# Attention of a fused transformer layer: the order of score, row-maximum and value matmuls changed from batches of two units to phases of four

## The diff under test

The 24 score units of a step are taken in six phases of four. In a phase TensorE issues the scores of four units with a row maximum ahead of each, the remaining maxima, and then the values of the same four units. In the half with eight key tiles the order of the tiles is 0, 4, 1, 5, 2, 6, 3, 7. The maxima of a step are spread 4, 6, 6, 5, 6, 5 over six phases. The shifts are transposed at the start of the last phase of a step, ahead of its scores, and maximum units 0 to 3 of the next set stand in that same phase; ScalarE copies the high part after the exponentials of the phase's first unit, VectorE makes the low part after its first maximum. The first output projection is placed by units instead of batches.

```diff
-SCORE_UNITS = [(pair, qc, j) for pair in range(2) for qc in range(2) for j in range(4 * qc + 4)]
+KEY_ORDER = [(0, 1, 2, 3), (0, 4, 1, 5, 2, 6, 3, 7)]
+SCORE_UNITS = [(pair, qc, j) for pair in range(2) for qc in range(2) for j in KEY_ORDER[qc]]
-BATCHES = NS // 2
+TOGETHER = 4
+PHASES = NS // TOGETHER
-SHIFT_AHEAD = 3
-MAX_PER_BATCH = [1, 2, 3, 3, 3, 3, 3, 3, 3, 3, 3, 2]
+SHIFT_AHEAD = 1
+MAX_PER_PHASE = [4, 6, 6, 5, 6, 5]
...
-INVERT_AT = 5
+INVERT_AT = 3
-SHIFT_AT = {it * BATCHES - SHIFT_AHEAD: it for it in range(1, STEPS)}
+SHIFT_AT = {it * PHASES - SHIFT_AHEAD: it for it in range(1, STEPS)}
-PROJ_AT = [2, 3, 4, 5]
+PROJ_AT = [4, 6, 8, 10]
...
-                    if v % 2 == 0 and it * BATCHES + v // 2 in SHIFT_AT:
-                        shift_rows(SHIFT_AT[it * BATCHES + v // 2])
+                    if v % TOGETHER == 0 and it * PHASES + v // TOGETHER in SHIFT_AT:
+                        shift_rows(SHIFT_AT[it * PHASES + v // TOGETHER])
...
-            for g in range((STEPS - 1) * BATCHES):
-                if g % BATCHES == INVERT_AT and g > BATCHES:
-                    invert_sums(g // BATCHES - 1)
-                for it, u in MAX_AT[g]:
+            for g in range((STEPS - 1) * PHASES):
+                if g % PHASES == INVERT_AT and g > PHASES:
+                    invert_sums(g // PHASES - 1)
+                for n, (it, u) in enumerate(MAX_AT[g]):
+                    if n == SHIFT_CLEAR and g in SHIFT_AT:
+                        shift_low(SHIFT_AT[g])
                     row_max(it, u)
                     if u == NM - 1:
                         shifts(it)
-                if g in SHIFT_AT:
+                if g in SHIFT_AT and len(MAX_AT[g]) <= SHIFT_CLEAR:
                     shift_low(SHIFT_AT[g])
...
-            def pe_batch(g):
-                it, b = divmod(g, BATCHES)
+            def pe_phase(g):
+                it, f = divmod(g, PHASES)
                 units = MAX_AT[g]
-                if it == STEPS - 1 and b in PROJ_AT:
-                    project_first(PROJ_AT.index(b))
-                for at in units[0:1]:
-                    max_scores(*at)
-                if b == 0:
+                if f == 0:
                     pe.wait_ge(b_rows, 32 * (it + 1))
                     pe.wait_ge(b_rows_init, max(1, min(it, 3)))
-                scores_of(it, 2 * b)
-                for at in units[1:2]:
-                    max_scores(*at)
-                scores_of(it, 2 * b + 1)
                 if g in SHIFT_AT:
                     transpose_shifts(SHIFT_AT[g])
-                for at in units[2:]:
+                for n in range(TOGETHER):
+                    v = TOGETHER * f + n
+                    for at in units[n:n + 1]:
+                        max_scores(*at)
+                    scores_of(it, v)
+                    if it == STEPS - 1 and v in PROJ_AT:
+                        project_first(PROJ_AT.index(v))
+                for at in units[TOGETHER:]:
                     max_scores(*at)
-                if b == 1:
+                if f == 0:
                     pe.wait_ge(b_vin[it % 2], 32 * (it // 2 + 1))
                     pe.wait_ge(b_init, 1)
-                if g:
-                    of, last = divmod(g - 1, BATCHES)
-                    for v in (2 * last, 2 * last + 1):
-                        values_of(of, v)
+                for n in range(TOGETHER):
+                    values_of(it, TOGETHER * f + n)
...
-            for g in range(STEPS * BATCHES):
-                pe_batch(g)
-            for v in (NS - 2, NS - 1):
-                values_of(STEPS - 1, v)
+            for g in range(STEPS * PHASES):
+                pe_phase(g)
```

More of the change, by code:

```diff
@@ L110, in link @@
         eng.wait_ge(self.sem, self.count)
-SCORE_UNITS = [(pair, qc, j) for pair in range(2) for qc in range(2) for j in range(4 * qc + 4)]
+KEY_ORDER = [(0, 1, 2, 3), (0, 4, 1, 5, 2, 6, 3, 7)]
+SCORE_UNITS = [(pair, qc, j) for pair in range(2) for qc in range(2) for j in KEY_ORDER[qc]]
 MAX_UNITS = [(h, i) for h in range(4) for k in range(QT // 2) for i in (QT - 1 - k, QT // 2 - 1 - k)]
 NS, NM = len(SCORE_UNITS), len(MAX_UNITS)
-BATCHES = NS // 2
+TOGETHER = 4
+PHASES = NS // TOGETHER
 EARLY = 3
-SHIFT_AHEAD = 3
-MAX_PER_BATCH = [1, 2, 3, 3, 3, 3, 3, 3, 3, 3, 3, 2]
+SHIFT_AHEAD = 1
+MAX_PER_PHASE = [4, 6, 6, 5, 6, 5]
 def spread_maxima():
-    at = [[] for _ in range(STEPS * BATCHES)]
+    at = [[] for _ in range(STEPS * PHASES)]
     for it in range(1, STEPS):
-        end = it * BATCHES - SHIFT_AHEAD
-        first, u, counts = end - BATCHES, 0, MAX_PER_BATCH
+        end = it * PHASES - SHIFT_AHEAD
+        first, u, counts = end - PHASES, 0, MAX_PER_PHASE
         if it == 1:
```

## The program it belongs to

```python
x = x + layernorm(attention(layernorm(x)))
x = x + layernorm(experts(layernorm(x)))

def attention(h):                      # per head, head size 32
    scores = q @ k.T / 32
    scores = where(causal, scores + slope * (key_pos - query_pos), lowest)
    attn = softmax(scores)             # needs the row maximum over the keys
    return (attn @ v) @ w_proj + b_proj
```

## Where the time went without the edit

| | |
|---|---|
| median of three runs | 837.04 us |
| span of the profiled execution | 835.3 us |
| TensorE busy (matmul) | 762.8 us, 91% |
| VectorE, ScalarE, GpSimd busy | 476.3, 381.3, 242.9 us |
| `row_max`, L1203 | 256 of them (8 forms), 776 ns mean without the reading of the accumulator |
| `exps`, L1007 | 384 of them, 583 ns mean |
| attention steps | from about 190 us to about 515 us of the span |
| window 300 to 325 us | TensorE 24.68, VectorE 16.18, ScalarE 15.37, GpSimd 9.11 us busy; granted clock 1.00 |
| window 325 to 350 us | TensorE 24.85, VectorE 16.05, ScalarE 15.78, GpSimd 10.48 us busy; granted clock 1.00 |
| copy of the high part of the shifts, L1015 | at 297.0 and at 338.3 us, one for each step |

### Profiler output for the unedited kernel

How to read it: one execution, slowest core, us unless ns; L and a number is a source line. 1 busy time by engine, 2 the same in 40 slices (tenths; PEclk the granted TensorE clock), 3 DMA queues, 4 the chain that set the end, 5 groups by cost and what they waited for, 6 DMA issues and landing times. The chain is left out here.

```text
span 835.3 us, 13914 instructions
## 1 busy us (share of the span) xinstructions
PE 762.8 (91%) x4674; PEld 488.2 (58%) x4674; DVE 476.3 (57%) x1161; ACT 381.3 (46%) x714; POOL 242.9 (29%) x203
## 2 busy tenths in 40 slices
PE   3999999989999999999899997999995959999975
PEld 3878777745555555555455443475663747777643
DVE  5634447856665666666566126376866416644176
ACT  5211221026666666656465638346465534444011
POOL 6000031362324343434333012033533630000571
PEclk9999999969999999999999999999998879999988
DMA  9644776570445788888972144343533239994374
GB/s 322 243 172 163 263 240 196 183 178 6 106 95 106 145 167 150 166 153 178 247 141 69 27 135 115 123 151 124 202 142 145 76 79 226 310 213 103 95 248 186
DMA packets 108257, 133.44 MB, mean 160 GB/s; under 512 B 51296, under 2 KB 70368, under 8 KB 107168
## 3 DMA queue, kind: packets, MB, share of 16 engines
q1 hardware_dynamic: 86208, 106.84, 45.0%
q0 software_dynamic: 15728, 19.73, 11.4%
q10 hardware_dynamic: 6256, 6.03, 2.1%
HBM read 84.53 MB, written 50.59 MB: 162 GB/s over the span
## 5 line engine op out<-in xcount | busy, mean ns | idle before, releaser
L1203 DVE CUSTOM_DVE_ANT_0 ps<-ps,alibi 128x1024 f32<-128x1024 f32 (+7 forms) x256 | 191.7, 776 | 110.3 <-PE ps L1611 83.6
L1007 ACT ACTIVATE probs<-ps,key_bias 128x512 f32<-128x512 f32 (+3 forms) x384 | 193.7, 583 | 130.5 <-PE ps L1687 89.1
L857 POOL TENSOR_SCALAR alibi<-rel_b,slp 128x1024 f32<-128x1024 f32 x32 | 91.1, 2847 | 260.1 <-DVE rowmax L1203 174.6
L1703 PE MATMUL ps<-probs,ones 128*32 128x512 f32 (+3 forms) x768 | 147.1, 504 | 0.0
L1703 PE MATMUL ps<-probs,v_st 128*32 128x512 f32 (+3 forms) x672 | 127.7, 501 | 0.2 <-ACT raw L1027 0.2
L1611 PE MATMUL ps<-k_st,q_st 96*128 96x512 f32 (+3 forms) x288 | 98.4, 396 | 5.1 <-DVE rowmax L1203 4.5
L1680 PE MATMUL ps<-q_st,k_st 98*128 98x512 f32 (+3 forms) x288 | 79.3, 362 | 4.8 <-ACT probs L1007 4.1
L1611 PEld LDWEIGHTS ps<-k_st,q_st 96*128 96x128 f32 x288 | 47.4, 189 | 52.8 <-DVE rowmax L1203 34.6
L1821 PE MATMUL ps<-xsT,w13r 128*128 128x256 bf16 (+1 forms) x552 | 66.2, 277 | 9.5 <-DMA xsT<-rows_by_expert 9.5
L1821 PEld LDWEIGHTS ps<-xsT,w13r 128*128 (+1 forms) x552 | 57.0, 107 | 20.9 <-issue 10.8
L1703 PEld LDWEIGHTS ps<-probs,v_st 128*32 128x32 f32 x672 | 33.9, 110 | 59.3 <-issue 26.7
(11 more groups left out here) (186 smaller groups left out, 1315.6 us busy)
## 6 DMA issues: line engine op xcount, KB each, us to landing
qk_split<-qk_out SPq DMA_DIRECT2D x32, 512.0 KB, 3.3
q_st<-qk_split SPq DMA_DIRECT2D x36, 256.0 KB, 4.3
k_st<-qk_split SPq DMA_DIRECT2D x36, 256.0 KB, 6.5
results_by_tile<-ro ACTq DMA_DIRECT2D x23, 256.0 KB, 3.6
w13r<-in_w POOLq DMA_DIRECT2D x16, 352.0 KB, 8.1
x_a<-in_x SPq DMA_DIRECT2D x4, 1024.0 KB, 5.9
v_rows<-v_out SPq DMA_DIRECT2D x16, 256.0 KB, 2.0
attended<-raw SPq DMA_DIRECT2D x16, 256.0 KB, 5.1
```

The lines of the kernel that those rows point to most:

```text
L857: pool.tensor_scalar(alibi[h % 2][:, :], rel_b[:, :], slp[:, it % GROUPS, h:h + 1], None, ALU.mult).then_inc(b_alibi, 1)
L1007: act.activation(probs[:, v % 4, e, 0:width], ps[:, score_bank(v, e), 0:width], ACT.Exp, bias=key_bias[it % 2][:, 2 * pair + e, j - 4 * qc ...
L1203: dve.tensor_tensor_reduce(scores, scores, alibi[h % 2][:, S - width:S], 1.0, -3e38, ALU.add, ALU.max, rowmax[:, h, i:i + 1]).then_inc(b_m ...
L1703: last = pe.matmul(ps[row:row + HD, VALUE_BANK, q0 - CH * qc:CH], lhsT, probs[:, v % 4, e, 0:width], start=j == 0, stop=j == 4 * qc + 3, t ...
```

## On the chip

The kernel now needs 2.3% more time.

| | before | after |
|---|---|---|
| median of the runs | 836.96 us (4 runs) | 856.08 us (854.91 to 858.45, 4 runs) |
| ratio to before | | 1.023, 95% interval 1.0211 to 1.0248 |
| span of the profiled execution | 835.3 us | 853.1 us |
| mean granted clock of TensorE | 0.966 | 0.966 |

The account below looks back on a forecast made before the run. TensorE was taken to bound attention, busy 24.7 to 24.9 us of each 25. The terms, -14.4 + 10 + 2 + 3 + 2 = +2.6 us, led to 839 us; the prediction was 838 us, range 826 to 848.

Parts of the forecast that it names:

- The direction it leaned to: Whole kernel against the one before: slower, chance 0.46; faster had 0.40 and within 0.2% had 0.14.
- Fewer changes between value products and the others: TensorE in attention: the 96 changes there and back are halved, 48 x 0.3 = 14.4 us less.
- The wait for the shifts' low part: Last phase of a step: maximum 1 needs it, TensorE stands some 1.6 us, in six steps 10 us more.
- The landing of the stored shift rows: Rows land up to 4.7 us after issue; in the last step, where no maxima remain, about 2 us show.
- VectorE's pace: Up to six maxima in one score stretch of 3.8 us run close to it: 0.4 us a step, 3 in all.
- ScalarE's pace: Last step: no maxima to fill in while scores wait for exponentials two units back, 2 us.
- My strongest way to the other side: Changes between product kinds cost more than read and the shift wait is the only real loss: about 828 us.

## Looking back

### Why the prediction was wrong

The prediction was 838 us (826 to 848), from a gain of 14.4 us and losses of 17 (which add up to 839.6); the kernel took 856.08 us, 19.1 us more than before. The direction it leaned to, at 0.46 against 0.40, was right and the size was not. The main cause of the measured outcome: in phases of four TensorE asks VectorE and ScalarE for a whole phase's work in a burst, through buffers that are two deep, and then leaves them idle while it runs the values. Shortening VectorE's row maxima and ScalarE's exponentials, with TensorE's products unchanged, took 13.3 us off the kernel in batches of two and 43.2 us off the one in phases of four (the latter with the copy and the subtraction that make the shifts moved ahead in their phase). So shortened, phases of four take 812.36 us and batches of two 824.09; with full instructions phases are 19.1 us slower. That it is the burst is shown by this; that deeper buffers would help is not, as no run changed their depth.

Term by term:

- Fewer changes between value products and the others, predicted 1.8 us a step (14.4 in all). Measured 1.55 us a step (3.04 to 1.49), and 11.7 us for the whole kernel where both engines' instructions were shortened, with the reserve that the shift parts were made first there too and that the kernel in batches of two stood 3.4 us once behind late reciprocals. Right, a little too large. The Trainium skill, "TensorEngine Tiling (Array Packing)", Key Properties, says that a change of tiling mode drains TensorE; the trace agrees, with 0.1 to 0.2 us lost each way between products over 32 columns and over 128.
- The wait for the shifts' low part, predicted 1.6 us in six steps. Measured 9.4 us in six waits, 1.56 each in the timeline. The reading was right, but the price was not additive: with the copy and the subtraction moved ahead, the wait went and the kernel took 855.53 us, 0.6 us less by the medians (by the ratios to the kernel before, measured beside each, 1.0199 against 1.023, some 2.6 us, and the intervals overlap). A step lost only 1.0 us of it, as VectorE's row maxima then set the pace in the same phase.
- The landing of the stored shift rows, predicted 2 us once. No such wait is in the profile after. Where both engines' instructions were shortened, TensorE did wait for landing shift rows, 2.2 us in three waits and 2.1 in one more.
- VectorE's pace, predicted 0.4 us a step. This is the step that failed. Lost time ahead of maxima rose by 3.8 us a step, 1.6 of them the shift wait, so 2.2 us a step are VectorE's, some 15 us in seven steps. I set up to six maxima against a score stretch of 3.8 us and called that close; six maxima at the mean of 776 ns are 4.7 us already, and by the mean the order of sizes is not seen. In the worst phase of each step a maximum of 1024 columns (1.23 us) is fourth of six and holds up the sixth product, 1.1 us lost each time. That is no lack of throughput, as VectorE had stood 0.82 us just before it. Reading only 128 columns for each maximum took 23.8 us off the kernel. The Trainium skill, "TensorEngine Tiling (Array Packing)", PSUM Bottleneck, says that packing speeds TensorE up but not the emptying of PSUM, which may become the bottleneck. The packing is the same in both kernels here, so only the second half can be seen, and in it the traces agree: the readers of PSUM hold TensorE up, by the order alone, with their busy time unchanged (VectorE 474.4 against 476.3 us).
- ScalarE's pace, predicted as nothing in steps that have maxima, 2 us in the last. This failed as well. I had maxima between the scores fill the time in which ScalarE works. With short units they do not: two 512-column exponentials take 1.2 us and the scores of a 128-column unit 0.1. Lost time ahead of scores and masks rose by 1.15 us a step, and, once VectorE was out of the way, shortening the exponentials took 19.3 us off. The last step, where I had put the 2 us, did not grow (49.5 us between the last output copies of two steps, 51.2 before): ahead of its scores and masks 4.2 us more were lost, but at the changes between values and scores 5.7 us less, as before the change TensorE waited for exponentials there.
- The mixed key order, of which I said nothing: alone in the kernel before it measures 835.81 against 837.93 us, and taking it out of the changed kernel makes that 9.5 us slower. It softens the loss: 0.5 us a step, 3 us in all, is read from undisturbed steps, and the rest of the 9.5 stays open.
- The reciprocals of the sums, moved from batch 5 to phase 3, of which I said nothing either. In the kernel before VectorE stood 3.5 us ahead of them once and TensorE 2.25 us behind it. The three profiles of kernels in batches of two have such a wait once each (2.25 to 3.4 us), those in phases of four have none.

My strongest way to the other side, 828 us, needed the shift wait to be the only real loss; with that wait gone the kernel stayed at 855.53.

### What to carry to other kernels

When work is regrouped into longer runs of one kind, do not weigh the engines by their mean busy share (VectorE 65%, ScalarE 61% from 300 to 325 us in the kernel before) but by the stretch in which they are asked; if the buffers between are two deep, the consumer must keep up inside that stretch, at its largest unit, and what it idles in the other stretch is lost. What would follow, and no run here tried, is to make the buffers deeper with the runs, or to place some of the consumer's work in the other stretch. And a wait that is read correctly from the timeline is worth only the distance to the next one behind it.

### What the runs showed of the hardware that was not expected

- A wait can hide in a "busy" TensorE: two products with 0.11 us of streaming stand in one row of 0.80 us, 0.65 of them counted as busy, while the second stands for a bank. From starts, a step of the kernel before had 8.8 us of lost time in 41.4, where the windows say 99% busy.
- The lower of TensorE's two clock levels (1.2 instead of 2.4 GHz) was granted for stretches of 3.4 us inside attention (beside a longer one at its start): two of them in the profile of the kernel before, two after, and five in the one with the copy and the subtraction of the shifts moved ahead. A step with one took 1.7 us more (46.25 against 44.6, 45.3 against 43.6). In the kernel before both came right behind TensorE's two longest pauses there: 2.4 us until 409.7, and the lower clock from 410.2; 2.5 us until 521.3, and the lower clock from 522.8. The second (window, length, busy time with instructions of TensorE, its weight loads, VectorE, ScalarE and GpSimd, granted clock, share of the DMA engines, GB/s):

```profile
519.00:521.30 2.30, 0.02 (x1) 0.02 (x1) 2.00 (x4) 2.25 (x4) 1.18 (x1) 1.00 0.00 0
521.30:522.80 1.50, 1.17 (x5) 0.65 (x5) 1.50 (x3) 1.50 (x4) 0.00 (x0) 1.00 0.02 5
522.80:526.20 3.40, 3.40 (x19) 1.22 (x23) 2.10 (x2) 1.26 (x4) 0.00 (x0) 0.51 0.00 0
```

  One in the kernel after followed a shift wait:

```profile
262.00:264.00 2.00, 0.97 (x5) 0.44 (x3) 1.21 (x2) 1.23 (x3) 0.43 (x1) 1.00 0.01 4
264.00:270.00 6.00, 5.47 (x34) 2.90 (x38) 2.79 (x9) 2.69 (x8) 1.16 (x4) 0.72 0.55 119
270.00:275.00 5.00, 4.83 (x40) 3.17 (x33) 2.55 (x8) 2.92 (x7) 0.18 (x1) 1.00 1.04 227
```

  The same wait in other steps (for one, from 309.2 to 310.8 us) had none behind it, so a pause of this size alone does not bring a fall. The step with this fall took 46.3 instead of 44.6 us. The Trainium skill, "TensorE: Matmul & The Clock Gate", A second HAM failure mode: psum-queue depth-cycling, says that a TensorE that idles briefly and often between groups of products has its clock fall and rise again. The traces agree only in part: such falls are there, but the kernel after idles more often than the one before and has as many, and those of the kernel before came behind single long pauses.
